# The first dense pass of a graph network in three sets of destination blocks instead of five

### What does this kernel compute?

```python
# x: (6250, 128) nodes; src, dst: 106250 edges (50000 random pairs in both directions, and self loops), sorted by dst
h = relu(layernorm(x));  x = x + L0(h)      # edge weights by an MLP, then a weighted segment_sum(h[src] * norm, dst)
h = relu(layernorm(x));  x = x + L1(h)      # two graph convolutions, segment_sum over all edges in each
h = relu(layernorm(x));  x = x + L2(h)      # one message pass, segment_sum over all edges
h = relu(layernorm(x));  x = x + L3(h)      # three graph convolutions
# every segment_sum after L0 uses the same edges: (adjacency counts) @ (table of node rows, scaled by degree)
```

### Which lines change?

The first pass has three sets, of 28, 13 and 8 blocks, where it had five, of 28, 10, 6, 3 and 2. So it has three spare blocks and not five: 52 units and not 54. Two blocks fewer of `adj` are zeroed, and `spare_sum` is added up in three steps. The diff also brings in code that could begin blocks of the second pass early, over the first 27 source blocks; `EARLY` is empty for all sets, so no such unit exists and its branches are not taken. The three cuts of a unit, between which the small dense layers are threaded, move from 17, 34 to 17, 33. The order of loads within a pass is the same.

```diff
-SETS = ((0, 28), (28, 38), (38, 44), (44, 47), (47, DB))
+SETS = ((0, 28), (28, 41), (41, DB))
 EARLIER = len(SETS) - 1
 SPARE = DB
 BLOCKS = DB + len(SETS)
...
-UNITS = [(0, w) for n, (w0, w1) in enumerate(SETS) for w in [SPARE + n, *range(w0, w1)]]
-UNITS += [(q, w) for q in range(1, LAYERS) for w in [SPARE, *range(DB)]]
+EARLY_C = 27
+EARLY = ((0, 0), (0, 0), (0, 0))
+PIECES_OF = {"spare": HALVES, "whole": HALVES, "early": ((0, EARLY_C // 2), (EARLY_C // 2, EARLY_C)), "late": ((EARLY_C, DB),)}
+UNITS = []
+for n, (w0, w1) in enumerate(SETS):
+    UNITS += [(0, SPARE + n, 0, DB, "spare")] + [(0, w, 0, DB, "whole") for w in range(w0, w1)]
+    UNITS += [(1, w, 0, EARLY_C, "early") for w in range(*EARLY[n])]
+for q in range(1, LAYERS):
+    UNITS += [(q, SPARE, 0, DB, "spare")]
+    UNITS += [(q, w, EARLY_C, DB, "late") if q == 1 and w < EARLY[-1][1] else (q, w, 0, DB, "whole") for w in range(DB)]
...
-SEGS = ((0, 17), (17, 34), (34, DB))
...
             for u in range(len(UNITS)):
-                q, w = UNITS[u]
-                split_spare = q > 0 and w == SPARE
+                q, w, u0, u1, kind = UNITS[u]
+                split_spare = q > 0 and kind == "spare"
                 one, older = block_of(u - 1), block_of(u - 2)
-                for third, (c0, c1) in enumerate(SEGS):
+                cuts = [u0 + -(-(u1 - u0) * third // 3) for third in range(4)]
+                for third, (c0, c1) in enumerate(zip(cuts, cuts[1:])):
                     add_sources(u, c0, min(c1, DB - 1) if split_spare else c1)
```

More of the change, by code:

```diff
@@ L64 @@
 LAYERS = 6
-UNITS = [(0, w) for n, (w0, w1) in enumerate(SETS) for w in [SPARE + n, *range(w0, w1)]]
-UNITS += [(q, w) for q in range(1, LAYERS) for w in [SPARE, *range(DB)]]
-FIRST = {q: UNITS.index((q, SPARE)) for q in range(LAYERS)}
+EARLY_C = 27
[8 more added lines that the diff above has]
+    UNITS += [(q, w, EARLY_C, DB, "late") if q == 1 and w < EARLY[-1][1] else (q, w, 0, DB, "whole") for w in range(DB)]
+FIRST = {q: UNITS.index((q, SPARE, 0, DB, "spare")) for q in range(LAYERS)}
+UNIT_OF = {unit[:2]: u for u, unit in enumerate(UNITS) if unit[4] in ("whole", "late")}
 BATCH_SHIFT = 5
-SEGS = ((0, 17), (17, 34), (34, DB))
 assert 1 << BATCH_SHIFT == S * RUN_TILES and RUNS % S == 0 and SLOTS <= P and DB <= DUMP and GROUPS * S <= KPAD and COLS <= KPAD
@@ L464, in windows @@
                 skip_runtime_bounds_check_because="a step's window is at most the last one, as the merge path has it")[1]
-        def half_number(u, half):
-            q, w = UNITS[u]
-            return 2 * (u if q == 0 else FIRST[1] + (q - 1) * DB + w) + half
-        SPARE_HALVES = {half_number(UNITS.index((0, SPARE + n)), half): 2 * n + half for n in range(len(SETS)) for half in range(2)}
+        PIECES = [(u, c0, c1) for u, (q, w, u0, u1, kind) in enumerate(UNITS) if kind != "spare" or q == 0
+                  for c0, c1 in PIECES_OF[kind]]
+        PIECE = {(u, c0): n for n, (u, c0, c1) in enumerate(PIECES)}
+        LAST_PIECE = {u: n for n, (u, c0, c1) in enumerate(PIECES)}
+        SPARE_PIECES = {}
+        for n, (u, c0, c1) in enumerate(PIECES):
+            if UNITS[u][4] == "spare":
+                SPARE_PIECES[n] = len(SPARE_PIECES)
         def spares(u):
-            return sum(w >= SPARE for _, w in UNITS[:u + 1])
+            return sum(unit[4] == "spare" for unit in UNITS[:u + 1])
         def block_of(u):
-            return UNITS[u] if 0 <= u < len(UNITS) and UNITS[u][1] < SPARE else None
+            return UNITS[u][:2] if 0 <= u < len(UNITS) and UNITS[u][4] in ("whole", "late") else None
         def uppings(q):
@@ L548, in _ @@
             sp.wait_ge(added, GROUPS * S)
[L549 to L561, removed]
+            for n, (u, c0, c1) in enumerate(PIECES):
+                q, w, u0, u1, kind = UNITS[u]
+                if kind == "spare" and c0 == 0:
+                    if w == SPARE + EARLIER:
+                        for s in range(S):
+                            sp.wait_ge(scattered[s], 16 * SCATTERS)
+                    else:
+                        sp.wait_ge(needed_set, 1)
+                        at_least = sp.value_load(needed[0:1, w - SPARE:w - SPARE + 1], min_val=16 * RUN_TILES, max_val=16 * SCATTERS)
+                        for s in range(S):
+                            sp.wait_ge(scattered[s], at_least)
                 after(sp, half_used, n - AR + 1)
-                if n - AR in SPARE_HALVES:
-                    sp.wait_ge(combined, SPARE_HALVES[n - AR] + 1)
+                if n - AR in SPARE_PIECES:
+                    sp.wait_ge(combined, SPARE_PIECES[n - AR] + 1)
                 sp.dma_start(halves[:, n % AR, 0:c1 - c0, :].rearrange("p c j -> p (c j)"),
                              adj_rows[w, :, c0 * P:c1 * P]).then_inc(half_in[n % AR], 16)
-                if q == LAYERS - 1 and half == 1 and 5 <= w < DB:
+                if q == LAYERS - 1 and c1 == DB and 5 <= w < DB:
                     b = w - 5
@@ L926, in add_sources @@
             def add_sources(u, c0, c1):
-                q, w = UNITS[u]
+                q, w, u0, u1, kind = UNITS[u]
                 for c in range(c0, c1):
-                    if c == 0:
+                    if c == u0:
                         after(pe, reduced, u - 2)
-                    if q > 0 and w == SPARE:
+                    if q > 0 and kind == "spare":
                         if c == 0:
@@ L940, in add_sources @@
                         continue
-                    n = half_number(u, int(c >= HALF_C))
-                    if c in (0, HALF_C):
+                    if (u, c) in PIECE:
+                        n, at = PIECE[u, c], c
                         pe.wait_ge(half_in[n % AR], 16 * (n // AR + 1))
-                    last = nc.tensor.matmul(ps_sum[u % 3], halves[:, n % AR, c - HALF_C * (c >= HALF_C), :],
+                    else:
+                        n, at = max((PIECE[u, b], b) for b in range(u0, c + 1) if (u, b) in PIECE)
+                    if kind == "early" and c in (0, u1 - 2, u1 - 1):
+                        pe.wait_ge(tabled, max(u1 - 2, c + 1))
+                    last = nc.tensor.matmul(ps_sum[u % 3], halves[:, n % AR, c - at, :],
                                             parts[q % 2][:, c, :, :].rearrange("p t d -> p (t d)"),
-                                            start=(c == 0), stop=(w >= SPARE and c == DB - 1))
-                    if c in (HALF_C - 1, DB - 1):
+                                            start=(c == u0), stop=(kind in ("spare", "early") and c == u1 - 1))
+                    if c + 1 == PIECES[n][2]:
                         last.then_inc(half_used, 1)
@@ L958, in turn_source @@
                 if LAYER[q]["kind"] == "update":
-                    pe.wait_ge(reduced, UNITS.index((q, w)) + 1)
+                    pe.wait_ge(reduced, UNIT_OF[q, w] + 1)
                     nc.tensor.transpose(ps_turn[:, 0, :], acc[:, w, :], ident[:, :])
@@ L1014, in _ @@
                         add_sources(FIRST[q], DB - 1, DB)
-                if w < SPARE:
+                if block_of(u):
                     add_spare(u)
@@ L1411, in take_spare @@
             def take_spare(u):
-                q, w = UNITS[u]
+                q, w = UNITS[u][:2]
                 if q > 0:
@@ L1415, in take_spare @@
                 else:
-                    dve.wait_ge(half_used, half_number(u, 1) + 1)
+                    dve.wait_ge(half_used, LAST_PIECE[u] + 1)
                 reduce_sum(u, summed_f[:, :])
@@ L1424, in combine @@
                 for half, (c0, c1) in enumerate(HALVES):
-                    n = half_number(u, half)
+                    n = PIECE[u, c0]
                     dve.wait_ge(half_in[n % AR], 16 * (n // AR + 1))
@@ L1432, in combine, with take_early @@
                                                 ALU.add).then_inc(combined, 1)
+            def take_early(u):
+                w = UNITS[u][1]
+                dve.wait_ge(half_used, LAST_PIECE[u] + 1)
+                reduce_sum(u, summed_f[:, :])
+                step(nc.vector.scalar_tensor_tensor(acc[:, w, :], summed_f[:, :], dinv[:, 1, w:w + 1], acc[:, w, :], ALU.mult, ALU.add))
             def take_sums(u):
-                q, w = UNITS[u]
+                q, w = UNITS[u][:2]
                 kind = LAYER[q]["kind"]
@@ L1494, in _ @@
                         set_table(*before)
-                    take_spare(u)
+                    if UNITS[u][4] == "spare":
+                        take_spare(u)
+                    else:
+                        take_early(u)
             set_table(LAYERS - 1, DB - 1)
```

### What does the profiler show before the change?

One profiled execution on the slowest core, in us unless ns is written; L12 is line 12 of the kernel. 1 busy time (PEld: TensorE's weight loads), 2 busy tenths in 40 slices (PEclk: granted clock), 3 DMA queues, 4 the chain that ended last, 5 costly groups with the idle time before them and its releaser, 6 DMA issues.

```text
span 5030.2 us, 78462 instructions
## 1 busy us (share of the span) xinstructions
PE 3926.2 (78%) x24648; PEld 2728.1 (54%) x24648; DVE 2728.9 (54%) x12237; ACT 1074.3 (21%) x3171; POOL 2180.4 (43%) x1747
## 2 busy tenths in 40 slices
PE   3555555555666666359958899999999999999999
PEld 2443443443555555236635566666666666666666
DVE  6988888888888888752212344434443333332111
ACT  1222222223666666200000011111110000000000
POOL 4777777777888888888888100000000000000000
PEclk7555555555555555579978899999999999999999
DMA  4888888887555555347645455545545565565665
GB/s 127 283 264 260 258 256 258 268 258 195 107 107 106 107 107 107 49 71 179 162 70 141 155 179 175 179 157 167 167 155 190 192 193 179 189 190 180 200 197 166
DMA packets 502585, 873.83 MB, mean 174 GB/s; under 512 B 168957, under 2 KB 349645, under 8 KB 495277
## 3 DMA queue, kind: packets, MB, share of 16 engines
q1 hardware_dynamic: 335148, 779.30, 48.6%
q0 software_dynamic: 162496, 87.75, 12.2%
q10 hardware_dynamic: 4544, 1.77, 0.2%
HBM read 714.37 MB, written 154.24 MB: 173 GB/s over the span
## 4 chain that ended last, share of the span: by engine, by line
PE 45%; POOL 36%; issue 12%; DMA 6%; DVE 2%; ACT 0%; POOLq 0%; SPq 0%; DVEq 0%
PE ps L944 39%; POOL adj L635 22%; POOL rows L627 14%; DMA adj<-count,place 2%; DMA rows<-table,src_of 2%; PE ps L975 1%; DMA h_rows<-rows 1%; PE ps L984 1%; PE ps L952 1%; PE ps L936 1%; PE ps L987 1%; PE ps L964 0%; DMA x<-in_x 0%; DVE spare_sum L1102 0%; DVE spare_sum L1057 0%
## 5 line engine op out<-in xcount | busy, mean ns | idle before, releaser
L944 PE MATMUL ps<-parts,halves 128*128 128x384 bf16 x14651 | 2496.2, 327 | 134.6 <-DMA halves<-adj 116.4
L944 PEld LDWEIGHTS ps<-parts,halves 128*128 128x128 f16 x14651 | 1436.3, 98 | 1026.6 <-issue 125.8
L635 POOL DMA_INDIRECT adj<-count,place x832 | 1309.0, 1573 | 264.3 <-issue 245.0
L627 POOL DMA_INDIRECT rows<-table,src_of x880 | 846.8, 962 | 317.7 <-issue 252.0
L1402 DVE TENSOR_REDUCE summed_f<-ps 128x128 f32<-128x384 f32 x255 | 142.2, 558 | 1393.5 <-PE ps L952 1369.7
L879 PE MATMUL ps<-dst_mlp,onehot_t 128*128 x2640 | 367.8, 232 | 156.7 <-DVE pre L1271 102.1
L910 PE MATMUL ps<-rows,onehot 128*128 128x128 f32 x1760 | 437.8, 430 | 2.1 <-ACT onehot L732 2.0
L756 ACT COPY source_t<-ps 128x128 f32<-128x128 f32 x196 | 52.2, 266 | 1656.2 <-PE ps L964 1656.2
L879 PEld LDWEIGHTS ps<-dst_mlp,onehot_t 128*128 128x128 bf16 x2640 | 274.8, 104 | 239.7 <-issue 179.3
L910 PEld LDWEIGHTS ps<-rows,onehot 128*128 128x128 f32 x1760 | 399.3, 331 | 3.6 <-ACT onehot L732 3.6
L893 PE MATMUL ps<-weight_parts,onehot_b 128*128 128x4 bf16 x880 | 131.2, 184 | 310.5 <-DVE weight_parts L1294 307.2
(11 more groups left out here) (236 smaller groups left out, 3516.5 us busy)
## 6 DMA issues: line engine op xcount, KB each, us to landing
halves<-adj SPq DMA_DIRECT2D x299, 800.0 KB, 4.4
halves<-adj SPq DMA_DIRECT2D x299, 768.0 KB, 4.4
adj<-slot_of SPq DMA_DIRECT2D x54, 1568.0 KB
h_rows<-rows SPq DMA_DIRECT2D x220, 256.0 KB, 3.8
rows<-h_rows SPq DMA_DIRECT2D x220, 256.0 KB, 3.8
key_row<-key_list SPq DMA_DIRECT2D x208, 256.0 KB
low_row<-low_list SPq DMA_DIRECT2D x220, 128.0 KB, 3.4
rows<-table,src_of POOLq DMA_INDIRECT x880
```

The costliest lines, as they stand in the source:

```text
L627: nc.gpsimd.indirect_dma_start(out=rows_0[:, g % RING, s, :], out_offset=None, in_=table[:, :], in_offset=bass.IndirectOffsetOnAxis(ap=src ...
L635: nc.gpsimd.indirect_dma_start(out=adj[:, :], out_offset=bass.IndirectOffsetOnAxis(ap=place[:, k:k + 1], axis=0), in_=count16[:, k:k + 1], ...
L944: last = nc.tensor.matmul(ps_sum[u % 3], halves[:, n % AR, c - HALF_C * (c >= HALF_C), :], parts[q % 2][:, c, :, :].rearrange("p t d -> p ...
```

### What were the times without the change?

| what | value |
|---|---|
| median of three runs | 5037.68 us |
| the profiled execution, its time / its span | 5031.98 us / 5030.2 us |
| TensorE matmuls busy | 3926.2 us (78% of the span) |
| GpSimd busy | 2180.4 us (43%) |
| the 832 scatters (line 635), busy, first start to last start | 1309.0 us, from 1212.0 to 2783.5 us |
| matmuls of the dense passes (line 944) | 14651, idle before them 134.6 us, 116.4 us of it for loads of `adj` |
| chain that ended last, by line | TensorE L944 39%, GpSimd scatter L635 22%, GpSimd gather L627 14% |

### What was predicted before the run?

The prediction took the scatters to bound the kernel where the change acts, with TensorE following. Its terms summed as 5037.7 + 54.7 - 5 = about 5087 us, with a range of 5079 to 5096 us.

### Faster or slower?

Run time went up by 0.91%.

The changed kernel took 5082.74 us (median of 4 runs, 5080.06 to 5085.01) against 5037.27 us before (4 runs, 5035.75 to 5037.81): 45.5 us slower, ratio 1.0091 with a 95% interval of 1.0073 to 1.0108. The profiled execution took 5082.83 us with a span of 5080.6 us. The kernel before has a span of 5030.2 us, but its profiled execution (5031.98 us) was some 5 us faster than its median, so the two traces differ by 50.4 us, not by 45.5.

A forecast was written before the change was run, and what follows sets the result against it.

The forecast's parts named there:

- the scatters and not TensorE set the end of the first pass: First pass: scatters bound it, TensorE follows; the time between the last set's start and the second pass is exposed in full.
- the two saved spare units bring nothing: First pass: the two spare units taken out lay ahead of the last wait, so they gain nothing.
- TensorE waits 8.24 us at the second set and 26.71 us at the last: First pass of the kernel before: TensorE waits 8.24 us at the second set's start, 26.71 us at the last's.
- the second set would begin near 2545 us and be done near 2675 us, off the path: Second set: begins near 2545 us in place of 2481, runs 14 units until about 2675 us, none on the path.
- Six units more at 9.12 us, 54.7 us: Last set: nine units behind the last scatter instead of three; six more at 9.12 us add 54.7 us.
- the slow first matmuls behind a wait were paid already: Last set's start: the slow first matmuls, 17 in 4.99 us, were already paid at the old wait.
- Some 4 us back from scatters that run beside fewer loads: Scatters in the first pass: fewer matrix loads beside them, 1.88 against 2.0 us a scatter, give back some 4 us.
- 1 us from two zeroings less: First pass: two fewer zeroings save perhaps 1 us.

### Why was the prediction right?

The cause, outright: the change lets nine units of matmuls lie behind the last scatter where three lay; a unit is one block of the matrix against all 49 source blocks, and each one more takes 9.12 us. From the start of the last scatter to the second pass the traces show 90.82 us in place of 36.10 us, and 54.72 us is six units. With the last set of 8 blocks cut into 6 and 2 and nothing else changed, the kernel took 5034.53 us, no slower than before (5038.72 us on that chip); cut into 3 and 5 it took 5063.00 us, half way. The new code with the old five sets took 5038.63 us.

- That the scatters and not TensorE set the end of the first pass: right. TensorE stood still 114.17 us ahead of the last set in the changed kernel, and the last set's loads left 3.0 us after the last scatter's start (2782.11 against 2779.09 us). With the second set put back to its early start and the last set left at 8 blocks, that wait grew to 169.04 us and the kernel took 5090.09 us.
- That the two saved spare units bring nothing: right. They lay ahead of that wait. The kernel with sets of 28, 10, 3 and 8 works one unit more than the changed one and has the same stretch behind the last scatter, 90.3 against 90.8 us.
- That TensorE waits 8.24 us at the second set and 26.71 us at the last: both are right, but the longest wait of the kernel before, 81.44 us at the third set, was not named. It lay off the path too, so the sum does not change.
- That the second set would begin near 2545 us and be done near 2675 us, off the path: right, 2543.00 us and 2672.6 us (2786.78 - 114.17). The second set's first load left after 673 scatters had started before and after 705 now, one batch of 32 more, and an undelayed scatter starts every 1.86 us (2783.49 - 2781.63).
- Six units more at 9.12 us, 54.7 us: the term is exact, 54.72 us in the traces.
- That the slow first matmuls behind a wait were paid already: right. The first 17 matmuls took 4.99 us behind a wait of 26.71 us before and 5.11 us behind 114.17 us after; with no wait ahead of them they take 2.93 us.
- Some 4 us back from scatters that run beside fewer loads, and 1 us from two zeroings less: the first has about the right size but not the right reason, so its size is in part luck; for the second there was no row, and it was not seen. The last scatter started 4.40 us earlier while the first one started 0.7 us later (1212.7 against 1212.0 us). The code before and the new code with the old sets, which do the same loads, differ by more than that, 1571.5 and 1577.9 us from the first scatter's start to the last one's.

The reason given was that a scatter is slower beside loads. The traces show that loads beside the scatters are not by themselves what counts: scatters are delayed in the first 35 us or so of a set, and hardly anywhere else behind the first set. The changed kernel in the windows where its second set opens, where the same set goes on, and late in the pass (length, GpSimd busy with its count, granted clock, DMA share, GB/s; a scatter cut by a window's edge is counted in it):

```profile
2541.00:2575.00 34.00, 25.91 (x16) 0.88 0.78 238
2575.00:2640.00 65.00, 54.34 (x36) 1.00 0.74 180
...
2668.00:2775.00 107.00, 89.65 (x58) 0.53 0.22 0
```

The kernel before in the same late window, in which its third set has just opened and its fourth opens:

```profile
2668.00:2775.00 107.00, 86.38 (x54) 0.96 0.57 139
```

With the new code and the old sets:

```profile
2668.00:2775.00 107.00, 84.10 (x53) 0.96 0.64 166
```

Beside 180 GB/s of loads in the middle of a set the scatters start every 1.86 us, as they do beside 0 GB/s; where the set opens, 16 take 34 us. In the first set, too, 143 ran in 266 us (1.86 us each) beside 161 GB/s. Added up over all distances of more than 1.95 us between two starts from 2475 us on, what they exceed 1.86 us by is 12.1 us in the kernel before and 14.1 us in the new code with the old sets, where three sets open beside the scatters; 8.2 us (sets of 28, 10, 3 and 8), 8.4 us (28, 13, 3 and 5) and 10.1 us (28, 13, 6 and 2), where two do; and 5.1 us in the changed kernel, where one does. So it is some 4 to 5 us for each set that opens before the scatters end. The Trainium skill (DMA: Bandwidth & Descriptors, "Issuing engines are not separate DMA queues") says that transfers issued by different engines end up on the same 16 DMA engines and interleave there. The windows agree in that both run side by side, and they show that this alone need not delay the scatters. Two things fall into the opening of the second set of the changed kernel: five loads issued at once (2538.3 to 2540.4 us) and an addition of its spare block on VectorE (from 2559.05 us). Scatters are late ahead of that addition (2544.53 to 2551.52 us) as well as behind it (2560.87 to 2571.99 us); what delays them was not tried and stays open.

The sum came to 5087 us and the measured median is 5082.74 us: a slowdown of 49.7 us was forecast from a base of 5037.7 us, 45.5 us was measured. Set against six units, 54.7 us, some 9 us came back by the medians and 4.3 us by the two traces, where 5 us was forecast. The base trace is some 5 us below its median, and 19 executions of the kernel before lie between 5033.43 and 5042.44 us, so the runs don't tell these apart.

### What carries over to other kernels?

Where a consumer in stages follows a producer that is slower, the time is the producer's end plus the first load and the work of the last stage. As long as the consumer still waits ahead of the last stage, cutting that stage small pays in full, and fewer or earlier stages before it pay nothing. When choosing the stages, read the start of the last one from the trace and count the units behind it; a total of waits is no guide, as the same idle time moves from one wait to another. Two stages less for the price of six units more behind the producer was a bad trade here, and four stages (28, 13, 6, 2) did as well as five. In these four the consumer was busy with the third stage until 7.9 us after the last scatter had started, so there the wait was just gone; a third stage with more work would have moved the end itself (worked out from the trace, not run).

### What did the runs show of the hardware?

TensorE's clock fell to the lower of its two levels in every wait of 26.71 us or more (a granted clock of 0.50 to 0.52 in the six kernels) and came back soon. The changed kernel in three stretches, the wait ahead of the last set, its first 5 us, and the rest of it (length, TensorE busy with its count, granted clock, DMA share, GB/s):

```profile
2674.00:2786.00 112.00, 0.00 (x0) 0.51 0.24 8
2786.80:2791.80 5.00, 5.00 (x18) 0.55 1.02 405
2791.80:2870.00 78.20, 78.20 (x506) 1.00 0.56 185
```

A granted clock of 0.5 is the 1.2 GHz level and 1.0 the 2.4 GHz level. The Trainium skill (TensorE: Matmul & The Clock Gate, "What's actually happening") has the array at 1.2 GHz when idle and at 2.4 GHz once it has been busy; the rows agree. The length of the wait hardly matters: a wait of 26.71 us and one of 114.17 us both cost about 2 us (4.99 and 5.11 us for 17 matmuls instead of 2.93), and over all kernels here, with waits of 8 to 169 us, the first 17 matmuls took 4.25 to 5.60 us with no order by the length.
